# The reads of the probability image issued from GpSimd's queue, not ScalarE's

### What is the reference?

```python
# layer: x (2, 8192, 1024); 16 heads of 64; OFFSETS = 0..32, 48, 64, 96, 128, 192, 256, ..., 1536
q, k, v = heads(layernorm(x) @ qkv_w.T + qkv_b)
qs = einsum('bhnd,od->bhno', q, scale_embed)
for i, o in enumerate(OFFSETS):
    qk = sum(q * shift(k, o), -1)
    logits[i] = qk / sqrt(64) * (1 + qs[..., i]) + pos_bias[i]     # masked where pos < o
p = softmax(logits)
out = sum_i p[..., i] * shift(v, OFFSETS[i])
attn = (out * if_gain) * sigmoid(y @ gate_w.T + gate_b) @ out_w.T + out_b
x = x + layernorm(attn)
x = x + layernorm(complex_ffn(layernorm(x)))
```

### What does the change do?

The three reads of `psp_img` in stage B2 are issued by GpSimd in place of ScalarE, and counted on `GQ` in place of `AQ`. What they wait for, and their place in the program, stay the same: before the sums of the same stage.

```diff
@@ stage_B2
         for ib in range(NB):
             src = bass.AP(t["psp_img"], ibase + ib * 128 * 2048, [[2048, 128], [1, 2048]])
             dst = pspsb[:, ib * 2048:(ib + 1) * 2048]
-            rd = S("scalar", lambda e, _o=dst, _i=src: e.dma_start(out=_o, in_=_i),
-                   (psp_wr[qt], pv_tok.get((qt - 1, 7))), ("AQ", 16), batch=("pr", qt))
+            rd = S("gpsimd", lambda e, _o=dst, _i=src: e.dma_start(out=_o, in_=_i),
+                   (psp_wr[qt], pv_tok.get((qt - 1, 7))), ("GQ", 16), batch=("pr", qt))
         psp_rd[qt] = rd
```

### What does the profiler show before the change?

One profiled execution on the slowest core, in us unless ns is written; L12 is line 12 of the kernel. 1 busy time (PEld: TensorE's weight loads), 2 busy tenths in 40 slices (PEclk: granted clock), 3 DMA queues, 4 the chain that ended last, 5 costly groups with the idle time before them and its releaser, 6 DMA issues.

```text
span 3047.0 us, 18335 instructions; the slowest of 8 cores (3030.2 to 3047.0 us)
## 1 busy us (share of the span) xinstructions
PE 800.8 (26%) x4872; PEld 376.6 (12%) x4872; DVE 1063.1 (35%) x1142; ACT 864.8 (28%) x952; POOL 325.5 (11%) x267
## 2 busy tenths in 40 slices
PE   0139765556410111111111111110111710001620
PEld 0114322222210000000000000000000300001310
DVE  1430110000035554465454456544453043233133
ACT  1543221112123322333222333322331332003333
POOL 1010000000001011110111111011112000210000
PEclk9999999768655555555555555555555855555765
DMA  2322112223222322222222222222324132002023
GB/s 70 104 69 21 14 12 31 56 54 62 71 94 50 72 62 67 60 63 51 61 60 63 71 60 63 48 59 58 71 57 100 30 117 91 5 11 69 28 98 123
DMA packets 396198, 184.97 MB, mean 61 GB/s; under 512 B 342880, under 2 KB 354160, under 8 KB 396096
## 3 DMA queue, kind: packets, MB, share of 16 engines
q10 hardware_dynamic: 205696, 68.63, 9.8%
q1 hardware_dynamic: 147568, 82.54, 8.7%
q0 software_dynamic: 42832, 32.64, 6.0%
HBM read 111.73 MB, written 78.32 MB: 62 GB/s over the span
## 4 chain that ended last, share of the span: by engine, by line
DMA 31%; DVE 19%; ACT 15%; PE 15%; issue 7%; POOL 7%; ACTq 5%; DVEq 1%; SPq 0%; POOLq 0%
PE kqps L325 7%; DVE rbuf L550 7%; DMA rimg<-rbuf 6%; ACT rbuf L551 5%; ACTq L591 4%; DVE bandx L513 3%; DMA qtok<-qts 2%; POOL ptmp L671 2%; DMA accTb<-acch 2%; POOL acch L672 2%; DMA q_img<-qtmp 2%; PE opps L757 2%; PE fps L904 2%; DMA ktok<-wcol 2%; DMA xt<-xs 2%
## 5 line engine op out<-in xcount | busy, mean ns | idle before, releaser
L535 PE MATMUL genps<-kfm,qsl 64*128 64x160 f16 (+2 forms) x768 | 92.7, 338 | 1204.3 <-DMA qtb<-qtok 657.7
L325 PE MATMUL kqps<-y1fm,wcol 128*128 128x512 f16 x1408 | 370.2, 419 | 51.8 <-ACT qtmp L367 29.5
L551 ACT CAST rbuf<-genps 128x640 f16<-128x640 f32 (+2 forms) x96 | 332.0, 3459 | 164.2 <-DMA psp_img<-Pb 73.7
L550 DVE CAST rbuf<-genps 128x640 f16<-128x640 f32 (+2 forms) x96 | 331.9, 3457 | 116.4 <-DMA rimg<-rbuf 109.2
L535 PEld LDWEIGHTS genps<-kfm,qsl 64*128 64x128 f16 x768 | 40.1, 115 | 1270.9 <-issue 1270.7
L325 PEld LDWEIGHTS kqps<-y1fm,wcol 128*128 128x128 f16 x1408 | 143.8, 106 | 234.5 <-issue 118.0
L667 POOL TENSOR_TENSOR acch<-vtok,Pb 128x1024 f16<-128x1024 f16 x16 | 44.4, 2773 | 1135.4 <-DMA rimg<-rbuf 1050.6
L604 ACT ACTIVATE t2b<-t2b 128x736 f32<-128x736 f32 x16 | 13.1, 816 | 516.5 <-DVE t2b L601 516.5
L597 DVE TENSOR_TENSOR t2b<-band,qsb 128x736 f32<-128x736 f16 x16 | 14.8, 926 | 323.2 <-DMA band<-rimg 323.2
L476 PE MATMUL pvps<-pspsb,vtok 128*64 128x128 f16 x384 | 112.0, 413 | 51.8 <-DMA band<-rimg 36.1
L481 ACT ACTIVATE outfl<-pvps,bvifg 64x128 f16<-64x128 f32 x128 | 46.5, 363 | 270.6 <-PE pvpsB L476 265.8
(11 more groups left out here) (122 smaller groups left out, 1594.8 us busy)
## 6 DMA issues: line engine op xcount, KB each, us to landing
pspsb<-psp_img ACTq DMA_DIRECT2D x48, 512.0 KB, 5.0
x1r<-x_img ACTq DMA_DIRECT2D x32, 512.0 KB, 3.2
xt<-xs POOLq DMA_DIRECT2D x28, 512.0 KB, 3.9
rimg<-rbuf SPq DMA_DIRECT2D x32, 416.0 KB, 2.4
rimg<-rbuf SPq DMA_DIRECT2D x32, 384.0 KB, 2.8
rimg<-rbuf SPq DMA_DIRECT2D x32, 320.0 KB, 2.2
xres<-xs ACTq DMA_DIRECT2D x16, 512.0 KB, 3.6
x_img<-x1t SPq DMA_DIRECT2D x16, 512.0 KB, 2.6
```

What stands on the lines that cost most here:

```text
L325: e.matmul(_o, _s, _m, start=_st, stop=_sp),
L535: e.matmul(_o, _s, _m, start=True, stop=True, tile_position=_tp), waits, ("TS", 1))
L550: cpf = (lambda e, _o=pout, _i=pin: e.tensor_copy(_o, _i)) if eng == "vector" else \
L551: (lambda e, _o=pout, _i=pin: e.copy(_o, _i))
```

### How fast was the old version?

| | |
|---|---|
| time, median of 2 runs | 3040.08 us (3037.26 to 3042.91) |
| time of the profiled execution | 3048.52 us |
| its span, slowest core | 3047.0 us (cores 3030.2 to 3047.0) |
| busy share: PE, DVE, ACT, POOL | 26%, 35%, 28%, 11% |
| chain that ended last: DMA, DVE, ACT, PE, POOL | 31%, 19%, 15%, 15%, 7% |
| `pspsb<-psp_img` on ACTq | 48 issues of 512 KB, 5.0 us from issue to landing |
| `xt<-xs` on POOLq | 28 issues of 512 KB, 3.9 us from issue to landing |

### What did the forecast say?

It took no engine as full and each of 16 rounds as one chain of waits; 1.6 us of issuing less 0.6 us of relief made net 1.0 us a round, 16 us in all: 3056 us, range 3038 to 3084 us.

### Did it help?

The edit cost 0.72% of the run time.

| | before | after |
|---|---|---|
| time, median | 3042.71 us (17 runs, 3035.94 to 3056.28) | 3061.62 us (18 runs, 3056.25 to 3095.49) |
| ratio | | 1.0072 (95% interval 1.005 to 1.0094) |
| profiled execution | 3048.52 us | 3059.24 us |
| its span, slowest core | 3047.0 us (3030.2 to 3047.0) | 3057.7 us (3038.4 to 3057.7) |
| busy: POOL, DVE, ACT | 325.5, 1063.1, 864.8 us | 329.3, 1037.8, 864.6 us |

The kernel is slower by 0.72%. Of 3042.71 us that is 22 us, with 15 to 29 us as the interval. The medians lie less far apart, 19 us; the ratio is close to that of the means, 3043.8 and 3066.0 us. The ratio leaves out runs in which the cores of one die ran at a lower clock.

A forecast was written before the change was run, and what follows sets the result against it.

The forecast's parts named there:

- 16 rounds: Attention loop: each of its 16 rounds, about 91 us, loses net 1.0 us, 16 us in all.
- Three issues on the chain, 1.6 us: POOL, before its first sum: issuing the three reads at 0.53 us each costs 1.6 us a round, 26 us over 16.
- the upward risk: POOL's issues beside a busy DVE may take twice 0.53 us: rounds cost 51 us, less relief 41, or 3081 us.
- What comes back, 0.6 us: POOL's products: starting 1.6 us later, POOL meets less of DVE's work and regains 0.6 us a round.
- bound of 1.0 plus 0.8 us: POOL's three products together: the most they can gain by meeting less of DVE's work, 1.0 plus 0.8 us.
- No gain on ACT: ACT's queue: the 1.29 us of issuing taken away lies off the chain, as ACT issues nothing more until the transpose lands.
- The strongest case against it: POOL's rounds: relief is whole, 1.8 us against 1.6 of issuing, gaining 0.2 us a round: 3037 us.

### Why was the prediction right, and where its sum was wrong?

It forecast 3056 us, with 3038 to 3084 us as the range, from 16 equal rounds at 1.0 us; 3061.62 us were measured. The direction held, and so did the mechanism for 15 of the 16 rounds: issues ahead of the sums stand on the chain, and part of their time comes back. That the total came so close is partly luck: a later round cost less than the 1.0 us forecast, and the largest single piece, 9 to 10 us in the first round, was missing.

**The main cause.** In program order the three reads stand ahead of POOL's sums, and they wait for all of the next tile's band writes. In the first tile the sums had needed only the probabilities, and of POOL's three products and three additions all but the last were done 40 us before DVE's two products. Behind the reads all six fall on the chain between the last band write and the transpose. With that wait alone added to the kernel before, and every DMA left on ACT's queue, the kernel took 1.0033 (1.0010 to 1.0057) times as long, 10 us; with only the first tile's reads moved to POOL 1.0029 (1.0004 to 1.0054), 9 us. That is nearly half of the 22 us. The traces agree: the end of the first tile's sums came 10.7 us later, of which its transpose gave 1.7 back. By the medians the shares are alike, but smaller: 9 us for the wait alone, 6 for the first tile's reads, of 19. From the second tile on the sums waited for the band writes already, through the transpose of the tile before, so there the order adds no wait. The prediction's step "16 rounds" failed: it read one round from the middle and held the first for equal. (It put that round at 91 us; it is 89.7, which changes nothing in the sum.)

**The later tiles.** With all reads but the first tile's on POOL the kernel took 1.0040 (1.0016 to 1.0063) times as long, 12 us over 15 tiles, 0.8 us each (9 us and 0.6 by the medians); the prediction had 1.0. Term by term:

- Three issues on the chain, 1.6 us: right. They took 1.57 to 1.64 us, most of them beside a product of DVE, so the upward risk, issues twice as long, did not come.
- What comes back, 0.6 us: too small. POOL's products and sums took 13.39 us behind the issues and 14.88 us without them: 1.49 us came back. DVE used the head start: its second product took 1.23 us and not 2.73, and POOL's first 2.23 and not 2.93. POOL's second product gave 0.53 us and its first addition 0.27 us, which the prediction's bound of 1.0 plus 0.8 us, from the products alone, did not count. The engines took turns: a product or addition that began beside one of the other engine ended only its own length, less some 0.14 us, after the other's end. What POOL gains is what is left of DVE's turn when POOL begins. The Trainium skill, in "GPSIMD Engine Reference", section "Specifications", says that GpSimd shares its SBUF interfaces with VectorE and contends with VectorE instructions that have two SBUF inputs or a 2-port mode. The trace agrees for the two-input products and additions: POOL's first took 1.91 us with nothing of DVE beside it and up to 2.93 us beside DVE's. A cast of DVE with one input was held up too (1.93 us beside POOL's addition, 0.20 without); whether it ran in such a mode, no row shows.
- Missing: 0.44 us. A DMA issue that stands first behind the wait began 0.65 us after the band write landed, a product 0.21 us after; 0.06 us of that is one semaphore wait more. With the reads put behind POOL's first product the gap was 0.21 us again, in the same kernel otherwise.
- Together 0.44 + 1.59 - 1.49 = 0.54 us a round, or 8 us over 15 tiles (9 us by the rows of the kernel with all but the first tile moved, whose rounds were 0.6 to 0.8 us longer than in two kernels with unchanged later tiles on the same chip). The 12 us have an interval of 5 to 19 us; whether some 3 us more are real, and where, stays open. So does why the rounds of the two profiled executions, before and after, differ by 0.3 us only.

**No gain on ACT: right.** The 1.29 us of issuing left ACT's queue and won nothing, because ACT issued nothing more until the transpose had landed, before as after. (Its busy time, 864.8 and 864.6 us, does not count issuing.) The Trainium skill, in "DMA: Bandwidth & Descriptors", section "Issuing engines are not separate DMA queues", says that DMAs begun from several engines run on the same 16 DMA engines, and that only the sequencer's time to begin them is saved. The trace agrees: the reads landed in 4.9 us in place of 5.0, and here even the sequencer's time was saved where nothing waited for it.

**The strongest case against it**, that the relief is whole and the kernel 3 us faster, was nearly right on its own term: 1.49 us came back of 1.59. It lost to two costs that it lacked like the forecast: the late start of the issue and the first tile.

**POOL's queue is not the cause.** Issued by POOL behind its last sum the reads cost 82 us (ratio 1.0269). The transpose then took 7.47 us in place of 4.04, which with the band reads behind it made 69 us over 15 rounds; and in the last tile, where PE waited for the reads, 12 us more went. With the reads issued at the same time by ACT the transpose took 9.24 us. Why it is slower there than behind POOL's issues stays open. The 256 KB load that POOL issued just ahead of it is not the reason, since in the last two tiles, without that load, it took 9.23 us.

### What carries over to other kernels?

When a DMA moves to another engine, its waits move with it, and everything behind it in that engine's program inherits them. Look at each round in which the work behind it was free before, the first and the last above all, and not only at one from the middle. A transfer that nothing needs soon still has a right hour: here beside POOL's sums it cost no time that a row shows, and beside the transpose on the chain 3.4 us of transpose a round. Where two engines take turns, as DVE and POOL did here, what a later start of the one wins back can be worked out from what is left of the other's turn.

### What was not expected of the hardware?

- When a DMA ended its wait, POOL began an elementwise product after 0.21 us and a DMA issue after 0.65 us (0.64 to 0.68 in the 112 rounds of the kernel with all but the first tile's reads moved), 0.06 us of it one semaphore wait more.
- A small DMA transpose (128x1024, f16) took 3.07 us in the last two tiles with no such load beside it, 4.07 us beside one load of 256 KB, and 7.47 or 9.24 us beside three loads of 512 KB, issued by POOL or by ACT.
- DVE and POOL did not slow each other in proportion but took turns, and even tiny work waited: DVE's cast of 128x80 took 1.93 us when it began beside POOL's addition and 0.20 us in the first tile, ahead of it. Starting first did not always win the turn: with the reads behind POOL's first product, DVE's addition began 0.40 us ahead of POOL's second product, during POOL's issues, and ended 0.56 us after it, at 2.87 us in place of 2.20.
